# Large aggregations of a graph network: all tiles written out, the unit loop counting in the value its waits compare with, sizes loaded once a tile on ScalarE

### Which function is being tuned?

```python
def _L0_gnn_ref(x, edge_index, W, a_left, a_right):     # N 6250, 100000 edges, H 8, C 32
    src = jnp.concatenate([edge_index[0], loops])
    dst = jnp.concatenate([edge_index[1], loops])
    Wh = (x @ W.T).reshape(N, H, C)
    e = jnp.einsum('nhc,hc->nh', Wh, a_left)[src] + jnp.einsum('nhc,hc->nh', Wh, a_right)[dst]
    e = jnp.where(e >= 0, e, NEG_SLOPE * e)
    e_max = segment_max(e, dst, num_segments=N)
    e_exp = jnp.exp(e - e_max[dst])
    denom = segment_sum(e_exp, dst, num_segments=N)
    alpha = e_exp / (denom[dst] + EPS)
    return segment_sum(Wh[src] * alpha[:, :, None], dst, num_segments=N).reshape(N, H * C)
```

### What was edited?

- The second aggregation has all its 49 tiles written out, as the first has; the loop over tiles and its helper go.
- The unit loop of VectorE runs over the value that its waits compare with, from `u0 + RU` to `u1 + RU`, and works out the unit's place in the chunk from it; the counts `taken` and `widened` start one lower, and what waits for `taken` elsewhere is lowered with them.
- ScalarE loads a tile's five sizes in `lay` and hands the ones that the next tile's loop needs on to it, so that a tile loads them once less.
- The running maximum `m` is one buffer that VectorE sets to a large negative value at a tile's end; ScalarE no longer lays that value out for each chunk, and `laid` counts three steps in place of four.
- The sum of the probabilities, the scaling of `den` and the scaling of `acc` wait for one another.

```diff
--- before.py
+++ after.py
@@ -903,7 +903,7 @@
         rings = self.rings(pool)
         with pool.Fori(0, rings) as r:
             for i in range(cfg.RING):
-                pool.wait_ge(self.taken, r * cfg.RU + (i + 1) * (SLOTS // UNIT))
+                pool.wait_ge(self.taken, r * cfg.RU + ((i + 1) * (SLOTS // UNIT) - 1))
                 h, at = i // self.half, i % self.half * SLOTS
                 if at == 0:
                     pool.wait_ge(self.idx_in[h], (r + 1) * 16)
@@ -969,18 +969,9 @@
 
 
 EARLY = 112
-SEGS = [(t, 1) for t in range(NT)]
-
-
-def over(eng, first, n, body):
-    if n == 1:
-        body(first)
-    else:
-        with eng.Fori(0, n) as i:
-            body(i + first)
-
-
-def aggregate(nc, cfg, H, C, table, info, ell, out, self_loop, S, beside, segs):
+
+
+def aggregate(nc, cfg, H, C, table, info, ell, out, self_loop, S, beside):
 
 
 
@@ -994,7 +985,7 @@
         st = Stream(nc, s, cfg, RW, table, ell, info)
         ring, taken = st.ring, st.taken
         sizes = s.sb("sizes", [1, 5 * (NT + 1)], I32)
-        er, m, bm, mn = s.sb("er", [P, 2 * H]), s.sb("m", [P, 2 * H]), s.sb("bm", [P, H]), s.sb("mn", [P, H])
+        er, m, bm, mn = s.sb("er", [P, 2 * H]), s.sb("m", [P, H]), s.sb("bm", [P, H]), s.sb("mn", [P, H])
         el, score, negs, zeros = s.sb("el", [P, GH + SC + SC]), s.sb("score", [P, SC + H]), s.sb("negs", [P, SC]), s.sb("zeros", [P, 1])
         assert cfg.max_slots // CH < 4096
         wide, part, summed = s.sb("wide", [P, UC]), s.ps("part", [P, UC]), s.sb("summed", [P, CW])
@@ -1004,6 +995,7 @@
         added, leaked, topped, raised, lowered, kept = [s.sem(n) for n in ("added", "leaked", "topped", "raised", "lowered", "kept")]
         scored, probs, tail, widened = s.sem("scored"), s.sem("probs"), s.sem("tail"), s.sem("widened")
         quartered, halved = s.sem("quartered"), s.sem("halved")
+        totalled, shrunk, reset = s.sem("totalled"), s.sem("shrunk"), s.sem("reset")
         scaled, folded, dens, combined = s.sem("scaled"), s.sem("folded"), s.sem("dens"), s.sem("combined")
         floored, inverted, tile_done, out_stored = s.sem("floored"), s.sem("inverted"), s.sem("tile_done"), s.sem("out_stored")
         beside.allocate(s)
@@ -1031,16 +1023,17 @@
                 beside.begin_vector(dve)
                 dve.memset(acc[:, :], 0.0).then_inc(const, 1)
                 dve.memset(den[:, :], 0.0).then_inc(const, 1)
+                dve.memset(m[:, :], NEG).then_inc(const, 1)
                 dve.wait_ge(st.info_in, 16)
                 of_tile = sizes[:, :].rearrange("p (t w) -> p t w", w=5)
                 dve.tensor_scalar(of_tile[:, :, 0], st.inf[:, I_NG:I_NG + NT + 1], 1.0, None, ALU.max).then_inc(sized, 1)
                 dve.tensor_scalar(of_tile[:, :, 4], st.inf[:, I_NK:I_NK + NT + 1], -1.0, 4096.0, ALU.mult, ALU.add).then_inc(sized, 1)
                 for w, first in ((1, I_NK), (2, I_C0), (3, I_K0)):
                     dve.tensor_copy(of_tile[:, :, w], st.inf[:, first:first + NT + 1]).then_inc(sized, 1)
-                dve.wait_ge(const, 4)
+                dve.wait_ge(const, 5)
                 dve.wait_ge(sized, 5)
-                dve.sem_inc(taken, cfg.RU)
-                dve.sem_inc(widened, cfg.RU + 1)
+                dve.sem_inc(taken, cfg.RU - 1)
+                dve.sem_inc(widened, cfg.RU)
                 acc3 = acc[:, :].rearrange("p (h c) -> p h c", h=H)
                 sc3 = score[:, 0:SC].rearrange("p (j h) -> p j h", h=H)
                 el3 = el[:, GH:GH + SC].rearrange("p (j h) -> p j h", h=H)
@@ -1051,77 +1044,77 @@
                                              prob[:, ds(u * UH, UH)].rearrange("p (j h) -> p j h", h=H).unsqueeze(3).to_broadcast([P, UNIT, H, C]),
                                              ALU.mult)
 
-                def tile(t, share=None):
+                def tile(t):
                     ng, nk, c0, k0, _ = sizes_of(dve, t)
                     with dve.Fori(0, nk) as k:
                         gg = c0 + k * ng
                         kk = dve.snap(k0 + k + 1)
                         u0, u1 = gg >> 3, (gg + ng) >> 3
                         nu = st.units(u1 - u0)
-                        dve.wait_ge(laid, kk * 4)
+                        dve.wait_ge(laid, kk * 3)
                         dve.tensor_tensor(sc3, el3, er[:, H:2 * H].unsqueeze(1).to_broadcast([P, SC // H, H]), ALU.add).then_inc(added, 1)
                         dve.wait_ge(added, kk)
                         dve.scalar_tensor_tensor(out=sc3, in0=sc3, scalar=0.2, in1=sc3, op0=ALU.mult, op1=ALU.max).then_inc(leaked, 1)
                         dve.wait_ge(leaked, kk)
                         dve.tensor_reduce(bm[:, :], sc3.rearrange("p j h -> p h j"), AX.X, ALU.max).then_inc(topped, 1)
                         dve.wait_ge(topped, kk)
-                        dve.tensor_tensor(mn[:, :], m[:, H:2 * H], bm[:, :], ALU.max).then_inc(raised, 1)
+                        dve.tensor_tensor(mn[:, :], m[:, :], bm[:, :], ALU.max).then_inc(raised, 1)
                         dve.wait_ge(raised, kk)
-                        dve.tensor_tensor(score[:, SC:SC + H], m[:, H:2 * H], mn[:, :], ALU.subtract).then_inc(lowered, 1)
+                        dve.tensor_tensor(score[:, SC:SC + H], m[:, :], mn[:, :], ALU.subtract).then_inc(lowered, 1)
                         dve.wait_ge(lowered, kk)
-                        dve.tensor_copy(m[:, H:2 * H], mn[:, :]).then_inc(kept, 1)
+                        dve.tensor_copy(m[:, :], mn[:, :]).then_inc(kept, 1)
                         dve.wait_ge(kept, kk)
                         dve.tensor_tensor(sc3, sc3, mn[:, :].unsqueeze(1).to_broadcast([P, SC // H, H]), ALU.subtract).then_inc(scored, 1)
                         dve.wait_ge(probs, kk)
                         first = u0 & 1
                         weigh(u1, nu + first, wide).then_inc(tail, 1)
+                        n0 = dve.snap(u0 + cfg.RU)
+                        n1 = dve.snap(u1 + cfg.RU)
                         dve.wait_ge(tail, kk)
                         dve.sem_inc(st.dve_passed, 1)
-                        with dve.Fori(0, nu) as u:
-                            n = dve.snap(u0 + u + (cfg.RU + 1))
+                        with dve.Fori(n0, n1) as n:
+                            u = nc.s_assert_within(n - n0, 0, CU - 2, skip_runtime_bounds_check_because="a chunk has 8 to 64 slots")
                             dve.wait_ge(widened, n)
-                            weigh(u0 + u, u + first, part).then_inc(taken, 1)
+                            weigh(n, u + first, part).then_inc(taken, 1)
                             dve.wait_ge(taken, n)
                             dve.tensor_tensor(wide[:, :], wide[:, :], part[:, :], ALU.add).then_inc(widened, 1)
-                        dve.tensor_reduce(dsum[:, :], prob[:, 0:SC].rearrange("p (j h) -> p h j", h=H), AX.X, ALU.add).then_inc(scaled, 1)
-                        dve.tensor_tensor(den[:, :], den[:, :], prob_scale, ALU.mult).then_inc(scaled, 1)
+                        dve.tensor_reduce(dsum[:, :], prob[:, 0:SC].rearrange("p (j h) -> p h j", h=H), AX.X, ALU.add).then_inc(totalled, 1)
+                        dve.wait_ge(totalled, kk)
+                        dve.tensor_tensor(den[:, :], den[:, :], prob_scale, ALU.mult).then_inc(shrunk, 1)
+                        dve.wait_ge(shrunk, kk)
                         dve.tensor_tensor(acc3, acc3, prob_scale.unsqueeze(2).to_broadcast([P, H, C]), ALU.mult).then_inc(scaled, 1)
-                        dve.wait_ge(widened, u1 + (cfg.RU + 1))
+                        dve.wait_ge(widened, n1)
                         dve.tensor_tensor(wide[:, 0:4 * CW], wide[:, 0:4 * CW], wide[:, 4 * CW:8 * CW], ALU.add).then_inc(quartered, 1)
                         dve.wait_ge(quartered, kk)
                         dve.tensor_tensor(wide[:, 0:2 * CW], wide[:, 0:2 * CW], wide[:, 2 * CW:4 * CW], ALU.add).then_inc(halved, 1)
                         dve.wait_ge(halved, kk)
                         dve.tensor_tensor(summed[:, :], wide[:, 0:CW], wide[:, CW:2 * CW], ALU.add).then_inc(folded, 1)
-                        dve.wait_ge(scaled, kk * 3)
+                        dve.wait_ge(scaled, kk)
                         dve.tensor_tensor(den[:, :], den[:, :], dsum[:, :], ALU.add).then_inc(dens, 1)
                         dve.wait_ge(folded, kk)
                         dve.tensor_tensor(acc[:, :], acc[:, :], summed[:, :], ALU.add).then_inc(combined, 1)
                         dve.wait_ge(combined, kk)
                         dve.wait_ge(dens, kk)
                         dve.sem_inc(st.dve_passed, 1)
-                    if share:
-                        share()
-                    done = t + 1 if isinstance(t, int) else dve.snap(t + 1)
+                    beside.vector(dve, t)
+                    dve.memset(m[:, :], NEG).then_inc(reset, 1)
+                    dve.wait_ge(reset, t + 1)
```

(56 more changed lines are left out.)

### Where does the old version spend its time?

The page is one execution under the profiler, slowest core; times in us unless marked ns, Lnnn a source line. Parts: engine busy times, 40 slices in busy tenths (PEclk is TensorE's granted clock), DMA queues, the critical chain, the costliest instruction groups (busy, mean ns, idle before and its releaser), DMA issues. The chain is left out here.

```text
span 10113.7 us, 55153 instructions
## 1 busy us (share of the span) xinstructions
PE 2297.3 (23%) x9111; PEld 1752.3 (17%) x9112; DVE 5569.8 (55%) x8728; ACT 1113.5 (11%) x2633; POOL 5271.3 (52%) x5411
## 2 busy tenths in 40 slices
PE   2112000000000001246554512000000000129995
PEld 1111000000000001135443411000000000126663
DVE  8764588887877677423232375465566555521111
ACT  1101000000000001112222201000000000002221
POOL 0025666666766644445555345766666766542221
PEclk6555555555555555578777755555555555559997
DMA  4051333433333353311111253333333333620004
GB/s 142 22 158 54 94 88 89 124 101 98 105 99 98 95 125 59 118 23 33 29 28 28 47 156 99 103 98 98 97 98 102 100 98 98 129 98 30 30 30 117
DMA packets 458098, 869.24 MB, mean 86 GB/s; under 512 B 175135, under 2 KB 294861, under 8 KB 448193
## 3 DMA queue, kind: packets, MB, share of 16 engines
q0 software_dynamic: 239536, 575.99, 22.9%
q1 hardware_dynamic: 167648, 182.04, 6.2%
q10 hardware_dynamic: 50788, 110.02, 3.2%
HBM read 693.35 MB, written 180.71 MB: 86 GB/s over the span
## 5 line engine op out<-in xcount | busy, mean ns | idle before, releaser
L914 POOL DMA_INDIRECT agg_ring<-table,agg_idx x4320 | 4209.3, 974 | 2415.4 <-issue 1305.7
L1049 DVE TENSOR_TENSOR agg_part<-agg_ring,agg_prob 128x2048 f32 x420 | 964.4, 2296 | 483.5 <-issue 405.2
L1085 DVE TENSOR_TENSOR agg_wide<-agg_wide,agg_part 128x2048 f32<-128x2048 f32 x420 | 960.4, 2287 | 14.4
L1797 PE MATMUL dense_tp<-all_ident,dense_xn 128*128 128x128 f32 x100 | 23.9, 426 | 2599.4 <-issue 2572.9
L1419 PE MATMUL agg_hp<-agg_xt,agg_w 128*128 128x256 f32 x1600 | 458.6, 446 | 544.4 <-ACT agg_ht L1389 280.5
L2219 DVE TENSOR_TENSOR experts_h<-experts_sg,experts_hp 128x682 f32<-128x682 f32 x106 | 91.8, 866 | 779.0 <-ACT experts_sg L2202 779.0
L2169 PE MATMUL experts_hp<-mixture_w,experts_xt 128*128 x1696 | 517.5, 457 | 0.6 <-ACT experts_xt L2198 0.6
L1797 PEld LDWEIGHTS dense_tp<-all_ident,dense_xn 128*128 128x128 f32 x100 | 20.3, 228 | 2601.1 <-issue 2573.7
L1419 PEld LDWEIGHTS agg_hp<-agg_xt,agg_w 128*128 128x128 f32 x1600 | 356.9, 227 | 634.4 <-ACT agg_ht L1389 298.0
L2140 POOL DMA_INDIRECT yc<-experts_ysb,experts_list x105 | 103.7, 987 | 684.5 <-DVE experts_ysb L2228 684.5
L1433 PE MATMUL agg_yp<-agg_w,agg_ht 128*128 128x256 f32 x1600 | 398.3, 407 | 267.7 <-remote 208.3
(11 more groups left out here) (420 smaller groups left out, 6535.2 us busy)
## 6 DMA issues: line engine op xcount, KB each, us to landing
agg_ring<-table,agg_idx POOLq DMA_INDIRECT x4320
y<-agg_ysb ACTq DMA_DIRECT2D x25, 1024.0 KB
rank_y<-y SPq DMA_DIRECT2D x10, 2560.0 KB
rank_x<-x SPq DMA_DIRECT2D x30, 640.0 KB
copies<-first_sort_words SPq DMA_DIRECT2D x16, 1024.0 KB, 23.0
copies<-last_sort_words ACTq DMA_DIRECT2D x16, 1024.0 KB
x<-rank_x SPq DMA_DIRECT2D x20, 640.0 KB
agg<-agg_res ACTq DMA_DIRECT2D x98, 128.0 KB
```

The source lines that it names most:

```text
L914: pool.indirect_dma_start(out=self.ring[:, to:to + self.RW], out_offset=None, in_=self.table, in_offset=bass.IndirectOffsetOnAxis(ap=index ...
L1049: return dve.tensor_tensor(to[:, :].rearrange("p (j h c) -> p j h c", j=UNIT, h=H), ring[:, ds(st.at(at_u), UNIT * RW)].rearrange("p (j w) ...
L1085: dve.tensor_tensor(wide[:, :], wide[:, :], part[:, :], ALU.add).then_inc(widened, 1)
```

### How long did it take before?

| | us |
|---|---|
| median of three runs | 10153.3 (10152.81 to 10157.51) |
| the profiled execution's own time | 10115.47 |
| its span | 10113.7 |
| VectorE busy | 5569.8 (55%) |
| GpSimd busy | 5271.3 (52%) |
| TensorE busy | 2297.3 (23%) |
| ScalarE busy | 1113.5 (11%) |

### What was predicted before the run?

The second aggregation was taken to be paced by GpSimd's gathers, with its wait for VectorE on the path. 10153 less 210 us of that wait and 10 us of smaller changes gave 9933 us, between 9880 and 10030.

### What happened to the run time?

The kernel needs nearly the same time, 0.25% less.

The changed kernel takes 10136.85 us (median of 20 runs) against 10158.44 us for the kernel before: a ratio of 0.9975, 95% interval 0.9969 to 0.9981. By the ratio that is some 25 us, a quarter of a per cent, and by the two medians 21.6 us, where some 220 us had been forecast. The ratio compares fast runs alone, as one run of the kernel before, at 16316.45 us, lay far outside the others. The two profiled executions differ by only 3.3 us of span (10113.7 and 10110.4 us), as the one of the kernel before took 10115.47 us, less than any of the 20 runs (in the experiments it took 10155.4 us on one chip and 10118.86 on another); so the profiles show where time went, and their differences need not add up to 25 us.

The account below looks back on a forecast made before the run.

Parts of the forecast that it names:

- What bounds the second aggregation: Second aggregation: GpSimd gathers set the pace, some 2190 us; on top GpSimd waits 256.8 us for VectorE to free ring slots.
- the loop over tiles causes VectorE's unnamed gaps: Second aggregation: written-out tiles lose most of VectorE's gaps (314.6 and 367.0 us); about 210 of GpSimd's 256.8 us come back.
- the gathers keep their pace: Second aggregation: 1728 gathers of 966 ns with about 0.30 us between them, some 2190 us, stay as they are.
- forecast 10 us faster: Unit loop's shorter register arithmetic, less the new waits and the memset: 10 us gained.
- The two sizes behind the 10 us: Shorter arithmetic may save a tenth or two of a microsecond a unit; waits and memset give back about half a microsecond a tile.
- Code brought in for the written-out tiles: Second aggregation: 48 more written-out tiles cost as much as the loop did, leaving about 10190 us; chance of slower 0.06.

### Why the prediction missed

It forecast some 220 us; the change gave about 25 (0.9975, interval 0.9969 to 0.9981).

**What bounds the second aggregation: right.** The gathers and GpSimd's waits for ring slots make its length. Before, 1669 us of gathers, 521 us between them and 257 us of waiting for VectorE are 2447 us, and the gathers span 2446.4 us. The change shortened the wait, to 146.2 us.

**That the loop over tiles causes VectorE's unnamed gaps (idle time for which the profile names no cause): wrong, and this step cost the forecast.** It was inferred from the first aggregation, which has its tiles written out and gaps of 23 us, none over 1.1 us. That reading stopped at 2800 us, and the first aggregation gathers to 3618.1 us. The same profile of the kernel before has from 2800 to 3650 us:

```profile
DVE agg_part L1049 <- issue: 67.5, 44, 4.2
```

So written-out tiles had gaps of up to 4.2 us as well, and the profile before already spoke against the inference. The runs then settled it. With the tiles of the second aggregation written out and nothing else changed, the gaps ahead of the unit loop's products were 426.6 us, against 314.6 with the loop, and the kernel ran at 0.9955 of before (0.9939 to 0.9971), some 46 us faster. With every other part of the change but the loop over tiles kept, they were 323.8 us, and the time was that of before (1.0007, interval 0.9998 to 1.0015).

**The main cause of the small gain.** In most of the second aggregation an instruction that VectorE's queue handles alone (register arithmetic, move, branch) often takes 0.7 us in place of some 50 ns, and such instructions follow each other mostly at 1.4 us. Where all five of a unit do so, the unit takes 7.0 us where its two operations need 4.6. Neither the loop over tiles nor the new way of counting changes that number of five. The run that shows that the gathers bring the slowness on leaves out every second gather: the same loops, the same instructions, and none of the loop's over 85 ns; the gaps fell from 480.9 to 6.9 us, and the kernel was 675 us faster in its one run, at 34.9 us a tile.

**That the gathers keep their pace (1728 of 966 ns, some 0.30 us apart, 2190 us): wrong as well, and this gave back most of the wait that went.** Writing out the tiles does remove work: with the rest of the change, VectorE's queue-only instructions in the second aggregation, the loads of sizes not counted, went from 1905 to 1667, about five a tile, and GpSimd waited 110 us less for VectorE. But the share of slow instructions rose from 0.52 to 0.72, so that more of them were slow in all (998 before, 1194 after), and a gather took 1004 ns in place of 966, which alone is 66 us. With the pauses between them the gathers took 2270 us. The second aggregation ended up 31 us shorter. The split between wait and gathers is not firm: a second profile of the same instructions has a wait of 190.9 us and gathers of 982 ns, and nearly the same length (2411.6 us against 2415.7). The exchange is seen the other way as well: with two semaphore increments more in each unit the changed kernel was only some 64 us slower, by two ratios from different chips, where 400 us or more of further idle time had been expected; GpSimd waited 278.7 us, and the slow share was 0.51. With half of the gathers the same two increments cost nothing that shows. That wait, slow share and gather time move against each other is measured; what drives the exchange was not tested.

**The first aggregation: forecast 10 us faster, measured slower in the profile.** Its gathers span 2635.9 us in place of 2611.2. On one chip a kernel with the old code there took 2622.5 us, and three with the new code took 2635.8, 2636.6 and 2637.7; on another chip two with the new code took 2623.4 and 2622.1. So on one and the same chip it is some 14 us, and the rest of the 25 may be a difference of chips. The two sizes behind the 10 us, a tenth or two of a microsecond saved a unit and half a microsecond given back a tile, stood on no row. The shorter arithmetic saved nothing: there are five queue-only instructions a unit as before, and the gap between two units is 0.44 us in place of 0.39. The new waits cost what they look like. From the sum of the probabilities to the accumulated result it took 4.00 us before,

```profile
2955.19 0.81 DVE L1086 TENSOR_REDUCE agg_dsum<-agg_prob 128x8 f32<-128x640 f32 x1
...
2958.78 0.41 DVE L1098 TENSOR_TENSOR agg_acc<-agg_acc,agg_summed 128x256 f32<-128x256 f32 x1
```

and 4.25 us after (start, duration):

```profile
2989.69 0.82 DVE L1081 TENSOR_REDUCE agg_dsum<-agg_prob 128x8 f32<-128x640 f32 x1
...
2993.52 0.42 DVE L1095 TENSOR_TENSOR agg_acc<-agg_acc,agg_summed 128x256 f32<-128x256 f32 x1
```

With some 0.1 us for the memset and 0.05 us a unit an estimate is about 0.6 us a tile (0.25 + 0.1 + 4.3 x 0.05), 28 us over 49 tiles, twice the 14 us. A single profile of the old code on that chip is thin evidence, so that the new waits slow this stage is likely rather than shown; the timed runs put all that is not the written-out tiles at 1.0007 (0.9998 to 1.0015).

**Code brought in for the written-out tiles, the way named for a slower end: it did not come about.** The kernel with only the tiles written out is the fastest of those that compute everything. The Trainium skill says in "Runtime: NRT & Kernel Launch", section "Instruction fetch mechanics", that a taken branch to code outside the loaded window stalls for a fetch, and gives that as a reason to unroll. Here the loop needed next to no fetches. Code packets (the first number) from 6290 to 8740 us in the kernel before:

```profile
q14 instruction: 2, 0.02, 0.0%
```

and in the changed kernel:

```profile
q14 instruction: 29, 0.24, 0.0%
```

Two packets before, 29 after, and the gaps were there in both: code loading explains neither the gaps nor the gain.

**What stays open.** Which part of the chip the gathers and the queues share was not found. That GpSimd gathers at the moment is neither enough nor needed. In the changed kernel it issued 80 gathers from 6390 to 6490 us without a wait, and none of VectorE's 70 queue-only instructions there was slow; from 6690 to 6740 us 29 of 34 were. In GpSimd's pauses, 2 to 8 us after a gather's end, 52 of 61 were slow, and later than 8 us none of 12. So in that kernel the slowness sets in after nearly 200 us of gathering (the first gather starts at 6317.4 us) and outlasts a short pause. It is also not settled why VectorE's queue is spared in the first two thirds of the first aggregation of the kernel before (no instruction over 600 ns up to 2600 us but loads of sizes) though GpSimd gathers there too, and though 157 of ScalarE's 876 were slow there. GpSimd's waits (368.1 us in the first aggregation, 256.8 in the second) and the sort's work on VectorE are the differences in view, and no run parted them. Nor did a run test whether the recording of the trace has a part in the slowness: each run has its core's span and granted clock, so none is known to be free of a recording.

### What carries over to other kernels?

An unnamed gap at the head of a loop is first to be laid beside the queue's own instructions in that stretch: count them per turn and read their median there and elsewhere, before the form of an outer loop is blamed. A reading of a stage has to cover the whole of it: the comparison that misled here left out the last third, where the gaps stood. Two stages that share a helper differ in what runs beside them; a gap that one lacks is no proof that the one difference in view would remove it in the other. Where two engines hinder each other, what one is spared can come back as a slower other, as here some 80 of 110 us did (66 in longer gathers, 14 between them): price a gain by the pair's pace, not by the wait that disappears.

### What did the runs show of the hardware?

A queue-only instruction of VectorE, ScalarE or SyncE often took 0.7 us, sometimes 1.4, in most of the second aggregation, where VectorE's had medians of 21 to 70 ns by kind with half of the gathers, the loads of sizes not counted. Such instructions of 0.7 us end on a step that two engines have in common, 0.70 us: VectorE's at 7424.86, 7426.96 and 7428.36 us, ScalarE's at 7424.85, 7426.26 and 7427.67 us of the changed kernel. In the second aggregation half to three quarters of VectorE's were slow with all gathers, and 0.00 to 0.01 with half of them. Gathers were longer in some stretches as well, but not in all where the queue was slow: in the changed kernel, with GpSimd hardly waiting for ring slots, a gather took 1.08 us in the mean from 8290 to 8690 us, and 0.956 us from 7790 to 7990 us, where 102 of VectorE's 150 instructions were slow.
